# A four-layer attention kernel: later value products, closer score items, narrow weights for the turned maxima, and their copy shared by two engines

### What is the reference?

```python
def _sdpa(q, k, v, bias=None):
    scores = jnp.einsum('bhnd,bhmd->bhnm', q, k) / jnp.sqrt(jnp.asarray(HD, q.dtype))
    if bias is not None:
        scores = scores + bias            # layer "s"
    attn = jax.nn.softmax(scores, axis=-1)
    return jnp.einsum('bhnm,bhmd->bhnd', attn, v)
...
q, k, v = (_split_heads(q), _split_heads(k), _split_heads(v))        # 16 heads of width 8
bias = _alibi_bias(ST, ST, H, x.dtype)
sa = _merge_heads(_sdpa(q, k, v, bias)) @ self_out_w.T + self_out_b  # layer "s"
x = _layernorm(x + sa, ln1_g, ln1_b)
...
ca = _merge_heads(_sdpa(q, kx, vx)) @ cross_out_w.T + cross_out_b    # layer "x"
```

### What was edited?

Value products of layers "x" and "2" come five ticks behind their items instead of three (the last of a batch stays at two). The items of layer "s" stand two ticks apart instead of three. The turning of the maxima uses 66 of the 128 columns of weights and writes 66 partitions. ScalarE copies the turned rows of the first pair alone; those of the second are copied by VectorE, behind the row maximum of the same tick, with a semaphore of its own, for which TensorE waits ahead of the turned scores of the second pair and before it uses the buffer again.

```diff
@@ -268,7 +268,7 @@
 VSREADY, KSREADY, SPLIT_K, FC0, LAST_KEYS, FOLDED = {}, {}, {}, {}, [], []
 MOVE_TICKS, K_OUT_TICKS = 4, 2
 SHIFT_LAG = {"0": 2, "s": 4, "x": 3, "2": 3}
-PV_LAG = {"s": 4, "x": 3, "2": 3}
+PV_LAG = {"s": 4, "x": 5, "2": 5}
 
 
 class Unit:
@@ -360,7 +360,7 @@
             _item.tick = _t
             TURN_AT[_t] = _item
             _group.t_items.append(_item)
-            _t += {"s": 3}.get(_s.layer, 2)
+            _t += 2
         _ti = _group.t_items
         _vs = [Values(_group, 0, _ti[0:2])]
         if _s.layer in "x2":
@@ -583,6 +583,7 @@
         zeros_made = sem("zeros_made")
         k_moved = [sem(f"keys_moved_{b}") for b in range(B)]
         q_lo_s = sem("low_parts_of_queries")
+        upper_copied = sem("upper_shift_rows_copied")
         ones_made, ident_made = sem("ones_made"), sem("identity_made")
         chunks_added = sem("chunks_added")
         done = {"PE": sem("steps_by_tensor"), "ACT": sem("steps_by_scalar"), "DVE": sem("steps_by_vector"),
@@ -731,7 +732,7 @@
                 heads = 1 if g.slot.layer == "0" else 2
                 for qt in range(2):
                     for j in range(heads):
-                        mm = pe.matmul(to[:, j * SQ + qt * P:j * SQ + (qt + 1) * P], maxima[:, 2 * qt + j, :], ident_r[:, :],
+                        mm = pe.matmul(to[0:66, j * SQ + qt * P:j * SQ + (qt + 1) * P], maxima[:, 2 * qt + j, 0:66], ident_r[:, :],
                                        start=True, stop=True)
                 mm.then_inc(turn_full, 1)
 
@@ -739,6 +740,8 @@
                 g, hp, cc = item.args
                 s = g.slot
                 pe.wait_ge(turn_free, g.shift.m + 1)
+                if s.layer != "0" and hp == 1:
+                    pe.wait_ge(upper_copied, g.n - B + 1)
                 banks = [ps_t[:, 2 * (item.m % T_SLOTS) + c, :] for c in range(2)]
                 if s.layer == "s":
                     pe.wait_ge(constants, 3)
@@ -765,6 +768,8 @@
                     pe.wait_ge(turn_free, item.m - T_SLOTS + 1)
                 if item.m >= T_SLOTS and ITEMS[item.m - T_SLOTS].kind == "probs3":
                     pe.wait_ge(copied3, ITEMS[item.m - T_SLOTS].k + 1)
+                if item.m >= T_SLOTS and ITEMS[item.m - T_SLOTS].kind == "shift" and ITEMS[item.m - T_SLOTS].args[0].n >= B:
+                    pe.wait_ge(upper_copied, ITEMS[item.m - T_SLOTS].args[0].n - B + 1)
                 if item.m >= T_SLOTS and ITEMS[item.m - T_SLOTS].kind == "k_s":
                     pe.wait_ge(done["DVE"], SPLIT_K[ITEMS[item.m - T_SLOTS].args[0]].n + 1)
                 if item.kind in ("scores", "shift", "probs3"):
@@ -964,6 +969,14 @@
                 dve.tensor_tensor_reduce(biased3[:, n % 2, :], ps_r[:, r.n % R_BANKS, 0:SK],
                                          neg_mask[:, r.group.slot.b * 2 + r.qt, :], 1.0, HUGE,
                                          ALU.add, ALU.min, neg_max3[:, n % 16:n % 16 + 1]).then_inc(row_free, 1)
+
+            def upper_shift(item):
+
+                g = item.args[0]
+                dve.wait_ge(turn_full, item.m + 1)
+                to = q_tiles[shift_rows(1), g.slot.b, 1, g.g, :, :].rearrange("p j q -> p (j q)")
+                dve.tensor_scalar(to, ps_t[shift_rows(1), 2 * (item.m % T_SLOTS), :],
+                                  -1.0 if g.slot.layer == "s" else 1.0, None, ALU.mult).then_inc(upper_copied, 1)
 
             def add_chunks(v):
 
@@ -1105,6 +1118,8 @@
                         split(r.group, r)
                 if t in TURN_AT and TURN_AT[t].kind == "probs3":
                     copy(TURN_AT[t])
+                if t in TURN_AT and TURN_AT[t].kind == "shift" and TURN_AT[t].args[0].slot.layer != "0":
+                    upper_shift(TURN_AT[t])
                 if t in PV_AT and PV_AT[t].group.slot.layer == "0":
                     add_chunks(PV_AT[t])
 
@@ -1136,10 +1151,9 @@
                     if g.slot.layer == "0":
                         ins = act.activation(shift0[:, of(b)], flat[0:2, 0:SQ], ACT.Identity)
                     else:
-                        for hp in range(2):
-                            to = q_tiles[shift_rows(hp), b, hp, g.g, :, :].rearrange("p j q -> p (j q)")
-                            ins = act.activation(to, flat[shift_rows(hp), 0:2 * SQ], ACT.Identity,
-                                                 scale=-1.0 if g.slot.layer == "s" else 1.0)
+                        to = q_tiles[shift_rows(0), b, 0, g.g, :, :].rearrange("p j q -> p (j q)")
+                        ins = act.activation(to, flat[shift_rows(0), 0:2 * SQ], ACT.Identity,
+                                             scale=-1.0 if g.slot.layer == "s" else 1.0)
                 elif item.kind == "q_s":
                     for r in range(2):
                         act.wait_ge(done["DVE"], item.scales[r].n + 1)
```

### Where does the old version spend its time?

How to read it: one execution, slowest core, us unless ns; L and a number is a source line. 1 busy time by engine, 2 the same in 40 slices (tenths; PEclk the granted TensorE clock), 3 DMA queues, 4 the chain that set the end, 5 groups by cost and what they waited for, 6 DMA issues and landing times.

```text
span 461.9 us, 6633 instructions
## 1 busy us (share of the span) xinstructions
PE 406.0 (88%) x2306; PEld 237.3 (51%) x2306; DVE 270.6 (59%) x670; ACT 255.5 (55%) x445; POOL 37.6 (8%) x29
## 2 busy tenths in 40 slices
PE   6898789878889998798989798888799999999984
PEld 2577455545545555344556445544355555545552
DVE  5454646457767767335765656665445856566741
ACT  2243366545566666564757566639456366467541
POOL 9942004000000000000000000000000000000000
PEclk9999889989999999999999899999999999999997
DMA  8604500421511150016000100000000000000000
GB/s 316 284 1 116 158 1 1 114 73 47 76 20 46 31 65 1 0 48 94 1 0 1 45 0 2 2 0 0 1 1 0 2 1 1 0 13 1 1 1 11
DMA packets 8896, 18.23 MB, mean 39 GB/s; under 512 B 1552, under 2 KB 6672, under 8 KB 8208
## 3 DMA queue, kind: packets, MB, share of 16 engines
q1 hardware_dynamic: 8864, 17.81, 14.9%
HBM read 11.12 MB, written 2.36 MB: 29 GB/s over the span
## 4 chain that ended last, share of the span: by engine, by line
PE 71%; DVE 12%; ACT 8%; issue 5%; DMA 2%; SPq 1%; DVEq 0%; ACTq 0%
PE ps_o L839 8%; PE ps_r L720 7%; PE ps_r L717 6%; PE ps_t L894 6%; PE ps_o L911 6%; PE ps_t L758 5%; DVE row_max L950 4%; PE ps_t L812 3%; PE ps_t L807 3%; PE ps_g L872 3%; PE ps_t L734 2%; PE ps_g L880 2%; PE ps_g L855 2%; PE ps_t L792 2%; PE ps_g L883 2%
## 5 line engine op out<-in xcount | busy, mean ns | idle before, releaser
L950 DVE TENSOR_REDUCE row_max<-ps_r 128x1 f32<-128x512 f32 x132 | 88.2, 686 | 30.2 <-PE ps_r L720 24.9
L720 PE MATMUL ps_r<-k_tiles,q_tiles 128*128 128x512 f32 (+1 forms) x192 | 86.8, 468 | 18.3 <-DVE row_max L950 8.1
L1127 ACT ACTIVATE probs<-ps_t 128x1024 f32<-128x1024 f32 x66 | 67.1, 1017 | 38.0 <-PE ps_t L758 32.3
L1227 ACT ACTIVATE probs<-biased,neg_max 128x512 f32<-128x512 f32 x64 | 46.1, 721 | 36.5 <-DVE neg_max L964 36.5
L720 PEld LDWEIGHTS ps_r<-k_tiles,q_tiles 128*128 128x128 f32 x192 | 36.8, 193 | 53.8 <-DVE row_max L950 25.7
L758 PE MATMUL ps_t<-q_tiles,k_tiles 128*128 128x512 f32 x160 | 55.1, 425 | 0.2 <-ACT probs L1127 0.2
L964 DVE CUSTOM_DVE_ANT_0 biased<-ps_r,neg_mask 128x512 f32<-128x512 f32 x64 | 41.6, 687 | 19.2 <-PE ps_r L717 18.4
L894 PEld LDWEIGHTS ps_t<-w_sb,probs 128*128 128x128 f32 x256 | 28.0, 140 | 23.2 <-issue 11.3
L894 PE MATMUL ps_t<-w_sb,probs 128*128 128x128 f32 x256 | 34.2, 277 | 4.7 <-ACT probs L1227 4.2
L954 DVE CUSTOM_DVE_ANT_0 biased<-ps_r,dist_b 128x256 bf16<-128x256 f32 x64 | 25.6, 422 | 20.0 <-PE ps_r L720 18.0
L758 PEld LDWEIGHTS ps_t<-q_tiles,k_tiles 128*128 128x128 f32 x160 | 30.0, 191 | 10.9 <-issue 2.9
(11 more groups left out here) (155 smaller groups left out, 597.4 us busy)
## 6 DMA issues: line engine op xcount, KB each, us to landing
w_sb<-rest_w SPq DMA_DIRECT2D x1, 4224.0 KB, 16.6
k_tiles<-k_dram_x SPq DMA_DIRECT2D x16, 128.0 KB, 5.2
q_tiles<-hidden SPq DMA_DIRECT2D x32, 64.0 KB, 2.0
k_tiles<-k_dram SPq DMA_DIRECT2D x16, 128.0 KB, 5.0
q_tiles<-hidden SPq DMA_DIRECT2D x8, 128.0 KB, 3.6
k_tiles<-ctx_n SPq DMA_DIRECT2D x4, 256.0 KB, 4.0
w_sb<-early_w SPq DMA_DIRECT2D x1, 832.0 KB, 6.1
ctx_sb<-ctx_t SPq DMA_DIRECT2D x1, 512.0 KB, 4.2
```

Source lines behind the costliest of these rows:

```text
L720: pe.matmul(to[:, 0:s.keys], q_tiles[:, s.b, r.hp, g.g, r.j, q], k_tiles[:, s.b, r.hp, g.g, 0:s.keys], start=True, stop=True).then_inc(row ...
L950: dve.tensor_reduce(to, src[:, 0:SK], AX.X, ALU.max, negate=True).then_inc(row_free, 1)
L1127: ins = act.activation(to.rearrange("p c j q -> p (c j q)"), flat, ACT.Exp)
L1227: act.activation(probs3[:, u.n % 3, :], biased3[:, u.n % 2, :], ACT.Exp, bias=neg_max3[:, u.n % 16:u.n % 16 + 1], scale=-1.0, accum_out=ro ...
```

### What were the times without the change?

| | |
|---|---|
| median of 3 runs | 463.62 us (463.3 to 466.28) |
| profiled execution, its own time | 463.87 us |
| its span | 461.9 us |
| mean granted clock of TensorE | 0.979 |
| TensorE busy | 406.0 us (88%) |
| VectorE busy | 270.6 us (59%) |
| ScalarE busy | 255.5 us (55%) |

### What did the forecast say?

The bound was taken as an exchange between TensorE and VectorE. Lag less copy, 1.05 - 0.69 = 0.36 us a group, made 5.8 us over 16 groups, counted as 5: 458.5 us predicted, range 452 to 465.

### Did it help?

The kernel now needs 1.5% less time.

The changed kernel takes 457.69 us (median of 4 runs, 455.42 to 458.27) against 463.77 us before (median of 4 runs, 463.3 to 466.28): a ratio of 0.9849 with a 95% interval of 0.98 to 0.9898, so 1.5% faster. The profiled execution took 457.85 us with a span of 456.1 us.

The account below looks back on a forecast made before the run.

Parts of the forecast that it names:

- VectorE's copy: Every group: second pair's copy costs VectorE 0.69 us, partly hidden while TensorE does turned scores and value products.
- The lag of the value products: Layers x and 2: value products leave the turned maxima's tick, which can give back 1.05 us a group.
- the view of what holds a group up: Cross-attention layers: an exchange between TensorE and VectorE, not one full engine, sets the 7.47 us a group.
- the hole: Layers x and 2: VectorE idles 1.05 us a group while TensorE does turned maxima and value products back to back.
- The narrow weights: Turning of the maxima: at most a tenth of a microsecond a group of 0.63 us saved, counted as none.
- The closer score items of layer s: Self-attention layer: the last score item comes a tick sooner, worth under 1 us.
- Taking it off ScalarE: ScalarE loses 24 x 0.587 = 14 us of busy time, off the path, worth next to nothing.
- The way to the slow side: VectorE's copy lands in row-maxima bursts TensorE awaits; 16.6 us new work, half exposed: 469 us; slower by over 1%: 0.13.

### Why the time was right and the path to it wrong

The change makes the kernel 1.5% faster (457.69 us against 463.77, ratio 0.9849, 0.98 to 0.9898) because of three small gains: the close score items of layer s, the narrow weights and the longer lag. Each made the kernel faster when run alone (ratios 0.9937, 0.9925 and 0.9957, none of the intervals holding 1), and the three together without VectorE's copy gave 0.9844 (0.9807 to 0.9882), which holds their product, 0.982. The forecast put nearly all of the gain on the lag. Which of the three is the largest is not shown, as their intervals overlap.

- **The lag of the value products: 16.8 us of idle time to be given back, about 2 us won.** The forecast said: the value products next to the turned maxima leave VectorE idle for 1.05 us a group in the 16 groups of layers x and 2; the lag gives that back, and with 0.69 us a group taken off for VectorE's copy that leaves 5.8 us, counted as 5. This is the step that failed, and with it the view of what holds a group up. With the longer lag alone the kernel took 462.67 us against 463.79 (0.9957, 0.9923 to 0.9991), and a group 7.38 to 7.40 us instead of 7.47 and 7.48. VectorE's idle time hardly held the group up; TensorE's work did: in a group of 7.48 us TensorE was busy for 7.30 us (by the profile, which models the ends of matmuls) and VectorE for 5.61 (the forecast had 5.9), and 0.20 us less work for TensorE, with the narrow weights, took 0.2 us off the group. Nor did the hole go away: VectorE idled 1.52 us a group in three pieces, where it had idled 1.79 us in two. TensorE also took on a new wait, 2.0 us over the kernel with the lag alone and 3.9 us in the changed kernel, for exponentials ahead of the turned scores. In the traces the lag won 1.8 us in layers x and 2 and 1.2 to 1.5 us behind the last turned maxima of layer 2.
- **The narrow weights, counted at nothing, gave 2 to 3.5 us.** The forecast allowed them at most a tenth of a microsecond a group and gave no working for it. With them alone the kernel took 461.85 us against 463.79, and the ratio, 0.9925 (0.989 to 0.996), makes it 3.5 us. The weight loads were not hidden behind the small matmuls: the load went from 190 to 138 ns, the four from 0.63 to 0.43 us and the group of layer x from 7.47 to 7.26 us, all of what TensorE saved. The groups of layer s gave back less, 6.93 to 6.90 and 7.61 to 7.56 us. The Trainium skill, "TensorE: Matmul & The Clock Gate", section "LDWEIGHTS (loading the stationary operand)", has a load's time go by its columns, columns / 1.2 ns, whatever the rows. By that figure 62 columns fewer would take 62 / 1.2 = 52 ns off a load (an estimate), and the trace agrees, with 52 ns. It does not agree on the whole load: the rule makes 107 and 55 ns of it, where the trace has 190 and 138, and the measured ones count.
- **The closer score items of layer s, counted at under 1 us, gave about 3.** With them alone the kernel took 460.93 us (0.9937, 0.9903 to 0.9971). Before, the second item stood a tick ahead of the next group's turned maxima; TensorE waited 17 times for a row bank in layer s, then 9 times. In every kernel with the close spacing the stretch from the first turned maxima of layer s to the first of layer x took 58.4 to 61.0 us, in every one without it 62.6 to 66.9 us. The changed kernel with the old spacing put back took 458.9 us against 465.14 (0.9874, 0.9827 to 0.992), slower than the change by only a quarter of a per cent, which the intervals do not tell apart. But it had 8.7 us of lost clock (span x (1 - granted clock)) where the changed kernel had 12.8, so the clock probably hid a part of what the spacing is worth: the stretch of layer s went from 58.5 to 64.0 us.
- **VectorE's copy, counted at 0.69 us a group, partly hidden: right in size (0.67 us), and hidden altogether in layer x.** The changed kernel with and without it gives 0.9849 and 0.9844. In layer x it fits into the very hole that the forecast wanted to close: with the copy alone the groups took 7.47 and 7.49 us, and VectorE idled 0.47 us behind the turned maxima instead of 1.05. Taking it off ScalarE was counted at next to nothing, since ScalarE waits for TensorE. No run tests that by itself, as the two ends of the move always came together.
- **The way to the slow side, 469 us from this copy.** The copy alone does take 469.57 us (1.011, 1.0056 to 1.0164). The forecast's mechanism, the copy landing where TensorE already waits for a row bank, is seen in layer s: that wait went from 7.2 to 8.5 us and the stretch from 65.0 to 66.9. More of the loss goes with TensorE's clock, which the forecast did not have: the lost clock rose from a median of 8.8 to 15.2 us, which at 0.64 us of time for each us lost, measured over 25 runs of the kernel before, is 4.1 us of the 5.8 (an estimate). With the close spacing the wait in layer s is 5.4 us with and without the copy; with the old spacing it is 7.9 us with the copy, the lag and the narrow weights. So it is the close spacing that takes the copy's price away there.

So 5.8 us were to come from the lag less the copy, nothing from the narrow weights and under 1 us from the spacing, where 2.0, 3.5 and 2.9 us were measured (the ratios less one, times 463.8), and no price was seen for the copy in company. The total of the parts, 8.4 us, is somewhat over the 6 to 7 us of the change, within the intervals. That the time came so near to the forecast's 458.5 us is luck: two terms that were too small covered one that was too large.

Left open: why TensorE's clock falls in one run and not in another at the same work, and so whether the copy's added waits or something else brought it down when the copy was alone; and what share of the spacing's gain comes from the score items and what from the value products of layer s, which come a tick sooner by the same edit.

### What carries over to other kernels?

Before idle time of one engine is counted as time to be won, look whether the other engine has work through it: here TensorE was busy for 7.30 of 7.48 us a group, and moving a block of its work by two ticks spread VectorE's idle time and won 0.08 us a group, while 0.20 us less work for TensorE won 0.2 us. In a stage that TensorE paces, count the weight loads of small matmuls as time of their own, and cut unused columns of weights. Where the granted clock differs between two kernels, compare it over all their runs before an engine's queue is blamed for the difference.

### What did the runs show of the hardware?

- In the kernel before, the granted clock was between 0.971 and 0.989 in 25 runs of one program, and the time between 467.4 and 461.5 us with it (correlation -0.95). In a low stretch of layer s, in the kernel with the copy alone, two matmuls of 128x512 in bf16 took 1.08 us instead of 0.61, sixteen value products 1.55 instead of 1.07.
- The clock can fall or stay at the same work: in the window from 40 to 42 us, with the same wait of 0.96 us in it, the granted clock was 1.00 in the profile of the kernel before and 0.59 in that of the kernel with the lag alone.
- The median lost clock was 15.2 us with the copy alone and 8.7 us with copy, lag and narrow weights together, against 8.8 and 11.6 us of the kernel before in the same comparisons. What decides this is not shown.
- A weight load of 128 columns took 190 ns and one of 66 columns 138 ns; four of them with their four matmuls of 128 columns took 0.63 and 0.43 us.
- The copy of 2 partitions x 512 elements from PSUM, with rounding to fp32r, took 588 ns on ScalarE and 671 ns on VectorE; the two run side by side in the changed kernel.
